# Keys projected two iterations ahead, x loaded batch by batch, and the matrix products of an attention loop put into other slots

**Profile.** How to read it: one execution, slowest core, us unless ns; L and a number is a source line. 1 busy time by engine, 2 the same in 40 slices (tenths; PEclk the granted TensorE clock), 3 DMA queues, 4 the chain that set the end, 5 groups by cost and what they waited for, 6 DMA issues and landing times. The chain is left out here.

```text
span 967.8 us, 17101 instructions
## 1 busy us (share of the span) xinstructions
PE 801.3 (83%) x6122; PEld 663.7 (69%) x6122; DVE 633.5 (65%) x1322; ACT 417.9 (43%) x644; POOL 435.8 (45%) x355
## 2 busy tenths in 40 slices
PE   3478999989999886377899999938898898898893
PEld 2356766767666554265788899937787787787783
DVE  5366777777777653767788733216777877867772
ACT  3237676666766553364344444412232222222220
POOL 3632333223332200745344477751746646546545
PEclk9769999999999998788899999977898998998997
DMA  8975678876887500596000023223452362341202
GB/s 262 109 100 92 85 100 101 100 92 88 102 101 97 70 4 1 144 247 148 1 23 22 22 89 127 77 89 111 59 134 79 55 140 61 79 105 36 86 13 23
DMA packets 83975, 84.05 MB, mean 87 GB/s; under 512 B 14701, under 2 KB 80774, under 8 KB 82880
## 3 DMA queue, kind: packets, MB, share of 16 engines
q1 hardware_dynamic: 69312, 73.22, 40.0%
q0 software_dynamic: 14592, 9.88, 6.2%
HBM read 32.63 MB, written 33.88 MB: 69 GB/s over the span
## 5 line engine op out<-in xcount | busy, mean ns | idle before, releaser
L497 DVE TENSOR_REDUCE row_max<-bankM 128x4 f32<-128x1024 f32 x128 | 157.0, 1227 | 95.0 <-PE bankM L611 92.7
L1458 POOL DMA_INDIRECT out_dram<-y_w,tok x80 | 134.5, 1681 | 137.0 <-DVE y_w L1557 89.0
L396 ACT ACTIVATE probs<-bankS 128x1024 f32<-128x1024 f32 x128 | 131.1, 1024 | 98.5 <-PE bankS L624 98.4
L1491 ACT ACTIVATE e_h_f<-e_bank_h,fc_b 128x512 f32<-128x512 f32 (+1 forms) x96 | 59.3, 618 | 203.9 <-PE e_bank_h L1592 162.8
L1279 PE MATMUL acc<-sh_hi,h_parts 128*128 128x256 f32 x512 | 103.0, 285 | 0.0
L611 PE MATMUL bankM<-k_st,q_st 50*128 50x256 f32 x512 | 67.2, 341 | 42.3 <-issue 21.3
L1637 PE MATMUL e_acc<-fc_hi,e_h_hi 128*128 128x256 f32 x320 | 94.5, 295 | 5.9 <-DVE e_h_lo L1571 5.9
L1592 PE MATMUL e_bank_h<-xeT_hi,fc_hi 128*128 128x512 f32 (+1 forms) x192 | 73.5, 383 | 23.1 <-POOL fc_lo L1442 11.6
L1021 ACT ACTIVATE h_parts<-bank_t,sh_b 128x512 fp32r<-128x512 f32 x64 | 44.0, 688 | 111.6 <-PE bank_t L1225 109.9
L1637 PE MATMUL e_acc<-fc_lo,e_h_hi 128*128 128x256 f32 x320 | 91.4, 286 | 0.0
L1637 PE MATMUL e_acc<-fc_hi,e_h_lo 128*128 128x256 f32 x320 | 91.4, 285 | 0.0
(11 more groups left out here) (229 smaller groups left out, 2089.1 us busy)
## 6 DMA issues: line engine op xcount, KB each, us to landing
slots_dram<-zero_row SPq DMA_DIRECT2D x1, 10400.0 KB, 45.5
k_st<-k_hi SPq DMA_DIRECT2D x64, 128.0 KB
q_st<-q_hi SPq DMA_DIRECT2D x64, 128.0 KB, 6.4
scratch<-in_fcT_dram SPq DMA_DIRECT2D x8, 1024.0 KB, 5.1
scratch<-slots_dram SPq DMA_DIRECT2D x8, 520.0 KB, 4.5
xe<-slots_dram SPq DMA_DIRECT2D x8, 520.0 KB, 4.6
ctx_raw<-in_ctxT_dram SPq DMA_DIRECT2D x16, 256.0 KB, 7.1
k_st<-k_lo SPq DMA_DIRECT2D x32, 128.0 KB
```

The source lines that it names most:

```text
L396: act.activation(probs[:, at:at + 2], bankS[:, :, :, :], ACT.Exp, scale=float(DK) ** -0.5).then_inc(exp_done, 1)
L497: dve.tensor_reduce(row_max[:, :, :, pair].rearrange("r c p -> r p c"), bankM[:, :, :, :], AX_X, ALU.max).then_inc(m_free, 1)
L1458: pool.indirect_dma_start(out=dram["out"].rearrange("b s d -> (b s) d"), out_offset=bass.IndirectOffsetOnAxis(ap=tok[m % 3][:, j:j + 1], a ...
L1491: act.activation(h_f[j % 2][:, 0:cols], bank_h[j % 2][:, 0:cols], ACT.Gelu, bias=b1[m // CH][:, j:j + 1]).then_inc(h_act, 1)
```

**Starting point.**

| what | before |
|---|---|
| time, median of 3 runs | 961.54 us (960.49 to 965.78) |
| profiled execution | 969.62 us, its span 967.8 us |
| TensorE busy | 801.3 us (83%) |
| VectorE busy | 633.5 us (65%) |
| ScalarE busy | 417.9 us (43%) |
| GpSimd busy | 435.8 us (45%) |
| row maxima (L497), 128 reductions | 157.0 us busy, 95.0 us idle before them |
| stack copies of k_hi and of q_hi | 64 DMAs each, 128 KB each |

**Computes.**

```python
x = x + attention(_layernorm(x), ctx, ctx, tau, delta, Wq, bq, Wk, bk, Wv, bv, Wo, bo)
x = x + ffn(_layernorm(x), ...)            # routing, shared expert, 8 experts

def attention(query, key, value, tau, delta, ...):
    q = _split_heads(query @ Wq.T + bq)    # (B, 16 heads, 256, 16)
    k = _split_heads(key @ Wk.T + bk)
    v = _split_heads(value @ Wv.T + bv)
    scores = einsum('bhqd,bhkd->bhqk', q, k) * tau + delta
    p_attn = softmax(scores / sqrt(16))
    x = einsum('bhqk,bhkd->bhqd', p_attn, v)
    return merge_heads(x) @ Wo.T + bo
```

**Modification.**

- Keys of batch i+2 are projected in slot 2 of iteration i and stacked from its slot 4; before, they were projected in slot 6 and stacked in slot 0 of the next iteration, ahead of the queries. The context loads and their splits move accordingly.
- Values of batch i+1 are projected whole in slot 6; before, those of batch i in halves in slots 1 and 2. A fourth `v1` buffer holds them.
- Slots 1, 3 and 5 hold on TensorE the scores and a product with the values alone; the transposes of slots 3 and 5 move to slots 4 and 6. Slot 7 keeps its transposes.
- x comes in one DMA of 256 KB for each batch, the first two ahead of the loop and the others in slot 4 from i = -3 on; before, in three DMAs of 1, 3 and 12 batches.
- VectorE's four fills of stacks ahead of its first statistics are shared out to GpSimd and to later slots.

```diff
-Q_RING, K_RING, V_RING = 3, 4, 3
+Q_RING, K_RING, V_RING = 3, 4, 4
...
+            return x_in[b % 4], 16 * (b // 4 + 1)
...
             xv = dram["x"].rearrange("b (c p) d -> p (b c) d", p=P)
-            first = FIRST * TOK_TILES
+
+            def load_x(b):
+                at = slice(b * TOK_TILES, (b + 1) * TOK_TILES)
+                sp.dma_start(x_res[:, at, :], xv[:, at, :]).then_inc(x_in[b % 4], 16)
...
-            sp.dma_start(x_res[:, 0:TOK_TILES, :], xv[:, 0:TOK_TILES, :]).then_inc(x_in[0], 16)
+            load_x(0)
+            sp.dma_start(delta[:, :], dram["delta"]).then_inc(delta_in, 16)
             load_weight(WK, "WkT")
             load_context(0)
-            sp.dma_start(delta[:, :], dram["delta"]).then_inc(delta_in, 16)
+            load_weight(WQ, "WqT")
             sp.dma_start(ident[:, :], dram["ident"]).then_inc(ident_in, 16)
-            load_weight(WQ, "WqT")
             sp.dma_start(b_qk[:, :, :], dram["b_qk"]).then_inc(bias_in, 16)
             sp.dma_start(tau[:, :], dram["tau"].partition_broadcast(P)).then_inc(bias_in, 16)
+            sp.wait_ge(delta_lo_ready, 1)
+            sp.dma_start(dram["delta_hl"], delta_hl[:, :, :].bitcast(F32)).then_inc(delta_out, 16)
+            load_x(1)
             load_context(1)
-            sp.dma_start(x_res[:, TOK_TILES:first, :], xv[:, TOK_TILES:first, :]).then_inc(x_in[1], 16)
             load_weight(WV, "WvT")
             load_weight(WO, "WoT")
             sp.dma_start(bv_col[:, :], dram["bv_col"]).then_inc(bo_in, 16)
             sp.dma_start(bo_row[:, :], dram["bo"].partition_broadcast(P)).then_inc(bo_in, 16)
-            sp.wait_ge(delta_lo_ready, 1)
-            sp.dma_start(dram["delta_hl"], delta_hl[:, :, :].bitcast(F32)).then_inc(delta_out, 16)
-            sp.dma_start(x_res[:, first:NT, :], xv[:, first:NT, :]).then_inc(x_in[2], 16)
             sp.wait_ge(delta_out, 16)
...
-                if s == 0:
-                    if live(i - 1):
-                        place_maxima(i - 1)
-                    if live(i + 1):
-                        place_keys(i + 1)
+                if s == 0 and live(i - 1):
+                    place_maxima(i - 1)
                 if s == 2 and live(i + 1):
                     place_queries(i + 1)
-                if s == 4 and 2 <= i + 3 < B:
-                    sp.wait_ge(ctx_lo_ready, i + 2)
-                    load_context(i + 3)
+                if s == 4 and live(i + 2):
+                    place_keys(i + 2)
+                if s == 4 and 2 <= i + 4 < B:
+                    sp.wait_ge(ctx_lo_ready, i + 3)
+                    load_context(i + 4)
+                if s == 4 and 2 <= i + 5 < B:
+                    load_x(i + 5)
...
+            pool.memset(k_st[0][:, :, :].bitcast(F32), 1.0).then_inc(ones_set[0], 1)
...
-                if s == 0 and live(i + 1):
-                    low_keys(i + 1)
+                if s == 0 and live(i + 2):
+                    low_context(i + 2)
                 if s == 2 and live(i + 1):
                     low_queries(i + 1)
-                if s == 3 and live(i + 2):
-                    low_context(i + 2)
+                if s == 4 and live(i + 2):
+                    low_keys(i + 2)
                 if s == 4 and live(i + 3):
                     normaliser(i + 3)
                 if s == 7 and live(i):
                     add_bo(i)
                 if i == -3 and s == 5:
+                    pool.memset(q_st[0][:, :, :].bitcast(F32), 1.0).then_inc(ones_set[0], 1)
...
+                    act.wait_ge(k_filled, b - 1)
...
-                if s == 4 and live(i + 2):
+                if s == 5 and live(i + 2):
                     high_xnT(i + 2)
-                if s == 3 and live(i - 3):
-                    high_oT(i - 3)
+                if s == 3 and live(i + 2):
+                    take_keys(i + 2)
                 sb_, pair = scores_of(i, s)
                 if live(sb_):
                     exponentials(sb_, pair)
...
                     take_maxima(i - 1)
                 if s == 1 and live(i + 1):
                     take_queries(i + 1)
-                if s == 2 and live(i + 2):
-                    high_context(i + 2)
-                if s == 3 and live(i):
-                    take_values(i)
+                if s == 2 and live(i - 3):
+                    high_oT(i - 3)
                 if s == 4 and live(i - 2):
                     take_sums(i - 2, 1)
                 if s == 6 and live(i + 3):
                     normalise(i + 3)
-                if s == 7 and live(i + 2):
-                    take_keys(i + 2)
+                if s == 7 and live(i + 1):
+                    take_values(i + 1)
+                if s == 7 and live(i + 3):
+                    high_context(i + 3)
...
-            for n in range(2):
-                dve.memset(k_st[n][:, :, :].bitcast(F32), 1.0).then_inc(ones_set[n], 1)
-                dve.memset(q_st[n][:, :, :].bitcast(F32), 1.0).then_inc(ones_set[n], 1)
-                if n == 0:
-                    dve.wait_ge(delta_in, 16)
-                    dve.tensor_copy(delta_hl[:, 0], delta[:, :]).then_inc(delta_hi_ready, 1)
+            def ones(stack, n):
+                dve.memset(stack[n][:, :, :].bitcast(F32), 1.0).then_inc(ones_set[n], 1)
 
             def low_weight(n):
                 dve.wait_ge(w_hi_ready, n + 1)
...
             def slot(i, s):
                 if live(i):
                     row_maxima(i, s)
-                if s == 0:
-                    if live(i + 1):
-                        high_keys(i + 1)
+                if s == 0 and live(i - 4):
+                    residual_statistics(i - 4, 0)
                 if s == 1 and live(i + 3):
                     statistics(i + 3)
                 if s == 2:
                     if live(i + 1):
                         high_queries(i + 1)
                     if live(i - 4):
-                        residual_statistics(i - 4, 0)
+                        residual_statistics(i - 4, 1)
                 if s == 3:
                     if live(i - 3):
                         low_oT(i - 3)
...
                         mean_variance(i + 3)
                 if s == 4:
                     if live(i + 2):
-                        low_xnT(i + 2)
-                    if live(i - 4):
-                        residual_statistics(i - 4, 1)
+                        high_keys(i + 2)
                 if s == 5 and live(i - 3):
                     add_residual(i - 3)
                 if s == 6 and live(i - 2):
                     divide(i - 2, 0)
+                if s == 6 and live(i + 2):
+                    low_xnT(i + 2)
                 if s == 7:
                     if live(i):
                         split_maxima(i)
                     if live(i - 2):
                         divide(i - 2, 1)
+                if i == -3 and s == 1:
+                    dve.wait_ge(delta_in, 16)
+                    dve.tensor_copy(delta_hl[:, 0], delta[:, :]).then_inc(delta_hi_ready, 1)
                 if i == -3 and s == 4:
                     low_weight(WK)
                     low_weight(WQ)
+                    ones(k_st, 1)
                 if i == -2 and s == 5:
                     low_weight(WV)
                     low_weight(WO)
                     dve.wait_ge(bo_in, 2 * 16)
                     dve.tensor_copy(bv_cols[:, :, :], bv_col[:, :, None].to_broadcast([P, DCH, P])).then_inc(bv_spread, 1)
+                if i == -1 and s == 4:
+                    ones(q_st, 1)
+                    ones(q_st, 2)
...
             def project_values(b, c):
                 if c == 0:
                     pe.wait_ge(w_ready, 3)
                     pe.wait_ge(kf_ready, min(b + 2, B))
+                    if live(b - 4):
+                        pe.wait_ge(x_added, b - 3)
                 ins = project_rows(bankA[1], WV, ctx_hi[:, b % 2], ctx_lo[:, b % 2], c)
                 if c == TOK_TILES - 1:
                     ins.then_inc(v_filled, 1)
...
             def project_outputs(b):
                 pe.wait_ge(w_ready, 4)
                 pe.wait_ge(oT_lo_ready, b + 1)
-                pe.wait_ge(v_ready, min(b + 4, B))
+                pe.wait_ge(kf_ready, min(b + 6, B))
                 for c in range(TOK_TILES):
                     ins = project_rows(bankA[1], WO, oT_hi, oT_lo, c)
                 ins.then_inc(y_filled, 1)
...
                     ins = pe.transpose(bankD[:, g * P:(g + 1) * P], u[:, g, c * P:(c + 1) * P], ident[:, :])
                 ins.then_inc(uT_filled, 1)
 
-            def project_keys(b):
-                pe.wait_ge(w_ready, 1)
-                pe.wait_ge(ctx_lo_ready, b + 1)
-                if live(b - 5):
-                    pe.wait_ge(x_added, b - 4)
-                if live(b - 2):
-                    pe.wait_ge(v_ready, b - 1)
-                project_columns(bankA[1], WK, ctx_hi[:, b % 2], ctx_lo[:, b % 2]).then_inc(k_filled, 1)
+            def project_keys(b, g):
+                if g == 0:
```

(50 more changed lines are left out.)

**Predicted.** TensorE was taken to hold work nearly throughout the attention loop, except one large hole at each batch's start. 961.5 - 22 (holes) - 6 (start) = 933.5 us, with 2 us taken back for x: 935 us predicted, range 922 to 952 us.

**Outcome.** The edit saved 3.0% of the run time.

The changed kernel takes 933.21 us (median of 4 runs, 930.07 to 936.49) against 962.06 us (median of 4 runs, 960.49 to 965.78) before: a ratio of 0.9695, 95% interval 0.9651 to 0.974, faster by 28.9 us.

What follows compares the result with a forecast made beforehand.

Steps and rivals of the forecast that it cites:

- The mechanism that was named: Start of each batch in the attention loop: queries' copies wait behind six copies of keys; keys put behind them close the hole.
- The size of the hole: TensorE's idle time before each next batch's first score rows: 1.48 us times 15 iterations, 22 us saved.
- The queries' landing: Queries' copies for the next batch, issued ahead of the keys', should land 2 to 3 us earlier.
- The new split of TensorE's work: Loop slots: worth nothing, as three light slots are bound by the row maxima's round trip and heavy ones get longer.
- The start: First score rows of the loop: 4 to 8 us earlier, say 6 us, from x in pieces and fills off VectorE.
- The 2 us taken back for x inside the loop: Attention loop: 2 us added back to the forecast time because x is now loaded inside the loop.
- The risk that was named: Loop: keys, context and x ahead make the maxima 2.5 us late in each of 16 iterations; about 970 us; slower 0.05.

**Why the prediction was right.**

The kernel became faster by 28.9 us, from 962.06 to 933.21 us; 935 us, in a range of 922 to 952 us, was forecast. The mechanism that was named is the one that the runs show. The number is close partly because errors offset each other, as told below.

**The main cause.** Before each batch's first score rows, queries and keys go by DMA into stacks, six copies of 128 KB each, all issued by SyncE in order. Before the change the keys of the next batch were copied first and the queries behind them, both for the same deadline. TensorE then stood still at the end of slot 7: that slot took 4.05 us where its work needs 2.26 us. Projecting the keys an iteration earlier lets their copies go out behind the queries' and land a batch later. With only the keys' copies (and the split that feeds them) put back into slot 0, the kernel took 961.92 us, the time before the change. With the keys' copies issued behind the queries' but without the iteration of slack it took 1022.67 us. So what the change buys is that six copies, not twelve, have to land between the queries' projection and the next batch. No run gave the keys their iteration of slack and still issued them ahead of the queries, so what the slack is worth without the order stays open.

The Trainium skill, page "DMA: Bandwidth & Descriptors", section "Queues, rings and completion order", says that on each DMA engine descriptors are consumed in ring order; by that rule a copy of the queries starts behind the copies of the keys that lie ahead of it in the same ring. The trace is in line with it: from issue to landing q_lo took 7.2 us behind the keys and 5.3 us ahead of them.

**The size of the hole.** 22 us were forecast, from one hole of 1.48 us times 15. The holes gave 22.2 us, and that is luck: there were 13 of them, not 15, as the first two batches end without one, and they were longer, 1.70 us on average. The one that was taken stood in a slot of 3.80 us, and the seven between 120 and 280 us average 4.05 us.

**What was left out.** The loop became 24.8 us shorter (315.6 to 290.8 us), more than the holes. The last batch alone became 4.1 us shorter, and slots 0 to 6 of the other batches 1.5 us longer. Before the change the hole ahead of the last batch was 2.63 us long, and TensorE then ran at a granted clock of 0.50, that is 1.2 GHz, so that slots 1 and 2 took 4.60 and 2.81 us instead of 2.57 and 1.98. The forecast had no term for the clock.

**The queries' landing.** They were to land 2 to 3 us earlier. That was low: in the mean of eight iterations their last copy was issued 2.2 us sooner after q_hi (4.1 instead of 6.3 us), and the median to landing was 1.9 us shorter. q_hi itself was ready 0.7 us earlier in the batch, as slots 0 and 1 are shorter. That last part isn't the gain: it was also there in most batches with the keys' copies back in slot 0, and the hole came back all the same. The underestimate made no difference, since the hole was closed with less.

**The new split of TensorE's work is worth nothing.** This held. Slots 0 to 6 sum to 16.05 us before and 16.07 us after, and with half of the key projection and the transposes back in the slots of the values products, the keys staying early, the kernel took 931.37 us. The light slots are held at 1.85 us by the row maxima, and the heavy ones took over the work. The Trainium skill, page "TensorEngine Tiling (Array Packing)", section "Key Properties", says that a change of tiling mode drains TensorE, which would favour fewer changes. The trace shows 0.17 us of idle weight loads between the full-array transposes of slot 7 and the values product, which would fit; no run here isolates such a cost. A slot rid of the full-array work waits for the maxima instead, 0.59 us in its weight loads.

**The start.** 6 us were forecast, from x in pieces and the fills moved off VectorE; the first score rows came 4.8 us earlier (36.6 to 31.8 us). With x in three transfers again they came at 34.3 us, so 2.5 us belong to x. The other 2.3 us were not tested alone. They go with the first queries' copies, whose issue began at 25.43 us before, right behind that of the keys' copies, which ended at 25.34 us. With x in three transfers it began at 23.19 us, and the keys' had ended by 20.85 us. That q_hi was ready earlier, at 23.12 instead of 23.91 us, is the smaller part.

**The 2 us taken back for x inside the loop** were not needed: the iteration is 18.35 us with x loaded ahead and 18.34 us with x inside.

**The risk that was named** was that keys, context and x ahead of the maxima would make these late, to some 970 us. It didn't happen: the DMA share rose from 0.77 to 0.85, and the waits for the maxima's copies that the trace names sum to 1.3 us over the whole loop. In one iteration the last load behind the keys' copies is issued by 217.73 us, and the maxima are sent at 221.07 us, 3.3 us later.

**The sum.** 961.5 - 22 - 6 + 2 = 935.5 us was forecast, given as 935; the trace shows 24.8 + 4.8 = 29.6 us up to the last score rows, and the medians 28.9 us. The start was 1.2 us too high, the 2 us taken back were not needed, and the last batch gave what was not counted.

**What to carry to other kernels.**

Where one queue carries two sets of copies with one deadline, ask which of them could be ready a round earlier, and move that one behind the other. The order alone isn't enough (1022.67 us), nor is computing the keys early while their copies still go out ahead of the queries' for the same batch (961.92 us); both together gave 28.9 us. Before moving work between the slots of a loop, look for the floor of the light slots: here a round trip of 1.85 us through a single PSUM buffer took back what the lighter slots gave. A wait that comes once in a round is better sized from all rounds than from one: the first two of the 15 had none here, and the others cost 0.64 to 2.70 us. Look also at the clock behind each wait.

**What the runs showed of the hardware.**

SyncE's issue of a DMA isn't of constant cost. Four copies of 128 KB took 2.49 to 4.28 us to issue in the kernel before, each time behind six others; so the number of copies ahead doesn't settle it. Two small ones took 6.60 us behind 3 MB of x where they took 0.67 us with x in pieces: part of a transfer's delay can be spent on the issuing queue, where later copies wait as well.

A hole can cost more than its length. After a stretch of 3.9 us in which TensorE was busy for 0.49 us it was granted 0.50, that is 1.2 GHz, over the following 4.2 us, and slot 0 took 4.19 us on average instead of 2.48. Shorter holes can do it too. In the kernel before, the granted clock stayed at 1.00, that is 2.4 GHz, behind holes of 1.3 to 2.2 us between 120 and 280 us, and fell to 0.50 behind one of 2.63 us. With the keys' copies put back into slot 0, one hole of 1.98 us left it at 1.00, and others of 1.95 and 1.56 us were followed by 0.54 (197.00 to 199.27 us) and 0.51 (236.60 to 238.19 us). So the length of the hole alone doesn't tell whether the clock falls. The Trainium skill, page "TensorE: Matmul & The Clock Gate", section "HAM oscillation — how this bites in real kernels", describes a loop that waits for DMA in every round and starts each one at the low clock; the trace of the kernel with the keys' copies behind the queries' and no slack agrees, as slot 0 took 3.28 to 4.26 us there in every batch from the third to the fifteenth.
